# Inverse roots of the norms: from ScalarE and VectorE to powers on GpSimd

**Profile.** How to read it: one execution, slowest core, us unless ns; L and a number is a source line. 1 busy time by engine, 2 the same in 40 slices (tenths; PEclk the granted TensorE clock), 3 DMA queues, 4 the chain that set the end, 5 groups by cost and what they waited for, 6 DMA issues and landing times.

```text
span 307.9 us, 5189 instructions
## 1 busy us (share of the span) xinstructions
PE 242.1 (79%) x1293; PEld 191.8 (62%) x1293; DVE 215.7 (70%) x632; ACT 164.7 (53%) x356; POOL 161.9 (53%) x229
## 2 busy tenths in 40 slices
PE   0298899889998991856149669999999989899870
PEld 0265465556566861853049558998988978789420
DVE  3767999899998769375516798667756665656363
ACT  3588547464465475742226534665656555556362
POOL 5339999967534410047711757873644545454031
PEclk9999999999996897865558798999999999999996
DMA  6442233000000000001112113232121112101813
GB/s 188 131 138 69 71 104 104 0 0 0 2 1 0 2 0 0 0 30 53 54 40 49 61 47 115 72 88 53 46 55 54 52 38 61 28 27 36 263 45 103
DMA packets 22453, 17.55 MB, mean 57 GB/s; under 512 B 3055, under 2 KB 21288, under 8 KB 22424
## 3 DMA queue, kind: packets, MB, share of 16 engines
q1 hardware_dynamic: 19384, 12.33, 14.4%
q0 software_dynamic: 2272, 4.72, 4.5%
q10 hardware_dynamic: 768, 0.15, 0.2%
HBM read 10.82 MB, written 6.38 MB: 56 GB/s over the span
## 4 chain that ended last, share of the span: by engine, by line
PE 51%; DVE 18%; POOL 11%; issue 8%; ACT 5%; DMA 4%; SPq 2%; ACTq 0%; DVEq 0%; POOLq 0%
PE s_ps L1050 7%; PE o_ps L1113 6%; POOL rows L596 5%; PE b_ps L1197 4%; PE o_ps L1226 4%; PE b_ps L1198 3%; PE b_ps L1199 3%; PE a_ps L1201 2%; PE a_ps L1203 2%; PE a_ps L1202 2%; PE w_ps L1226 2%; POOL gu L574 2%; DVE state L866 2%; DVE stats L790 2%; POOL down L576 2%
## 5 line engine op out<-in xcount | busy, mean ns | idle before, releaser
L612 POOL DMA_INDIRECT yrows<-raw_down,dest x39 | 40.7, 1043 | 40.7 <-DVE raw_down L1026 31.3
L596 POOL DMA_INDIRECT rows<-xr,goes x32 | 31.1, 972 | 31.0 <-DVE goes L960 22.1
L1011 DVE TENSOR_TENSOR h<-h,b_ps 128x344 f32<-128x344 f32 x55 | 27.8, 509 | 23.4 <-ACT h L745 23.2
L745 ACT ACTIVATE h<-a_ps 128x344 f32<-128x344 f32 x55 | 25.1, 458 | 30.6 <-PE a_ps L1203 30.5
L585 POOL TENSOR_TENSOR qs<-state,kfqg 128x512 f32<-128x512 f32 x32 | 40.9, 1279 | 0.0
L1226 PE MATMUL o_ps<-down,ht_hi 115*128 (+3 forms) x114 | 35.4, 345 | 0.6 <-DVE raw_down L1026 0.5
L1113 PE MATMUL o_ps<-qs,pick_v 128*128 128x512 f32 x64 | 34.0, 618 | 1.1 <-POOL qs L585 1.1
L1015 DVE TENSOR_TENSOR ht_lo<-s_ps,ht_hi 115x384 fp32r<-115x384 f32 x52 | 28.8, 555 | 7.9 <-ACT ht_hi L631 6.0
L866 DVE TENSOR_TENSOR_SCAN state<-kfqg,carry,s_ps 128x512 f32<-128x512 f32 x24 | 30.7, 1280 | 0.8
L1050 PE MATMUL s_ps<-ident,h 128*115 128x128 f32 x156 | 27.5, 288 | 3.4 <-DVE xt_lo L1005 3.4
L631 ACT ACTIVATE ht_hi<-s_ps 115x384 fp32r<-115x384 f32 x52 | 25.5, 490 | 8.7 <-PE s_ps L1050 8.4
(11 more groups left out here) (250 smaller groups left out, 676.2 us busy)
## 6 DMA issues: line engine op xcount, KB each, us to landing
raw_gu<-rows SPq DMA_DIRECT2D x39, 66.0 KB, 1.9
kfqg<-yrows SPq DMA_DIRECT2D x4, 512.0 KB, 5.7
raw_down<-in_L_ffn_we_down SPq DMA_DIRECT2D x24, 57.5 KB
raw_gu<-in_L_ffn_we_gate SPq DMA_DIRECT2D x8, 172.0 KB
raw_gu<-in_L_ffn_we_up SPq DMA_DIRECT2D x8, 172.0 KB
x_res<-in_L_attn_x SPq DMA_DIRECT2D x4, 256.0 KB, 4.0
out<-x_res SPq DMA_DIRECT2D x3, 256.0 KB, 2.3
yrows<-raw_down,dest POOLq DMA_INDIRECT x39, 2.3
```

The lines of the kernel that those rows point to most:

```text
L596: nc.gpsimd.indirect_dma_start(rows, bass.IndirectOffsetOnAxis(ap=goes[:, a, k, i - lo:i - lo + 1], axis=0), xr[:, i, k, :], None).then_in ...
L612: nc.gpsimd.indirect_dma_start(yrows, bass.IndirectOffsetOnAxis(ap=dest[:, slot:slot + 1], axis=0), yb[:, slot, :], None).then_inc(y_store ...
L745: nc.scalar.activation(h[:, a % 2, :], home(name, "gate")[:, 0:FD], ACT.Silu).then_inc(silu_made, 1)
L1011: nc.vector.tensor_tensor(h[:, a % 2, :], h[:, a % 2, :], home(name, "up")[:, 0:FD], ALU.mult).then_inc(h_made, 1)
```

**Old kernel.**

- time, median of 3: 306.78 us (306.66 to 311.39)
- the profiled execution: its time, its span: 309.66 us, 307.9 us
- mean granted TensorE clock: 0.909 of full speed
- TensorE busy: 242.1 us (79%)
- VectorE busy: 215.7 us (70%)
- ScalarE busy: 164.7 us (53%)
- GpSimd busy: 161.9 us (53%)

**Computes.**

```python
x = L0_attn_x                                        # (1, 2048, 128)
x = x + _layernorm(attn(_layernorm(x)))
x = x + _layernorm(moe(_layernorm(x)))
# attn: q, k = silu(x Wq), silu(x Wk); v = x Wv; f, g = sigmoid of two low-rank products
#   scan over tokens, per head: S = f * S + k v ; o = q S
#   og = o * g; og = og * rsqrt(mean(og * og over the 8 of a head) + EPS); out = og * norm_weight @ Wo
# moe: softmax over 8 experts, the best 2 of each token, their weights scaled to a sum of 1;
#   y = sum of weight * (silu(x gate) * (x up)) down, 344 wide, plus one shared expert
```

**Patch.** Every square root on ScalarE and the reciprocal on VectorE that followed it are gone. GpSimd adds eps to the variance and raises the sum to the power -0.5, two instructions with a wait on a semaphore between them. For the head norm ScalarE still moves the sums out of PSUM, now with the eps added by an Identity activation, and GpSimd takes the power in place. The powers stand in GpSimd's program at the places that the steps have in ORDER. The warm-up root of the final norm (a 128x1 activation) is gone too.

```diff
--- before.py
+++ after.py
@@ -202,6 +202,7 @@
         marks = sb("marks", [1, NE, SLOTS])
         numbers = sb("numbers", [1, NDIS])
         eps = sb("eps", [P, 1])
+        minus_half = sb("minus_half", [P, 1])
         fill = sb("fill", [P, ROW])
         spare = sb("spare", [P, YB_RING])
         dest = sb("dest", [P, YB_RING], I32)
@@ -322,6 +323,7 @@
         expert_hi = sem("expert_hi")
         expert_lo = sem("expert_lo")
         step = sem("step")
+        var_held = sem("var_held")
 
         x_var = sem("x_var")
         x_root = sem("x_root")
@@ -523,6 +525,7 @@
             expert_at = {e: k for k, e in enumerate([NE] + list(range(NE)))}
             nc.gpsimd.memset(ident[:], 0.0)
             nc.gpsimd.memset(eps[:], EPS)
+            nc.gpsimd.memset(minus_half[:], -0.5)
             nc.gpsimd.memset(head_of[:], 1.0)
             nc.gpsimd.memset(head_rows[:], 1.0)
             nc.gpsimd.memset(lower[:], 1.0).then_inc(pool_const, 1)
@@ -567,7 +570,34 @@
             nc.gpsimd.iota(numbers[:], pattern=[[1, NDIS]], base=0, channel_multiplier=0,
                            allow_small_or_imprecise_dtypes=True).then_inc(constants, 1)
 
+            held = [0]
+
+            def inverse_root(dst, var, signal):
+
+                nc.gpsimd.tensor_scalar(dst, var, EPS, None, ALU.add).then_inc(var_held, 1)
+                held[0] += 1
+                pool.wait_ge(var_held, held[0])
+                nc.gpsimd.tensor_tensor(dst, dst, minus_half[:].to_broadcast([P, dst.shape[1]]), ALU.pow
+                                        ).then_inc(signal, 1)
+
             for kind, a, s in order:
+                if kind == "E" and s == 1:
+                    lo, hi = (0, 1) if a == 0 else (1, CHUNKS)
+                    pool.wait_ge(x_var, hi)
+                    inverse_root(x_rs[:, lo * TILES:hi * TILES], x_mom[:, lo * TILES:hi * TILES, 1], x_root)
+                if kind == "L" and s == 3:
+                    pool.wait_ge(root_made, a + 1)
+                    nc.gpsimd.tensor_tensor(rs64[:], rs64[:], minus_half[:].to_broadcast([P, TILES * HEADS]),
+                                            ALU.pow).then_inc(rs_made, 1)
+                if kind == "L" and s == 10:
+                    pool.wait_ge(a_var, a + 1)
+                    inverse_root(a_rs[:], a_mom[:, :, 1], a_root)
+                if kind == "L" and s == 12:
+                    pool.wait_ge(n_var, a + 1)
+                    inverse_root(n_rs[:], n_mom[:, :, 1], n_root)
+                if kind == "F" and s == 4:
+                    pool.wait_ge(f_var, a + 1)
+                    inverse_root(f_rs[:, chunk(a)], f_mom[:, chunk(a), 1], f_root)
                 if kind == "X" and s == 1:
                     k = expert_at[a] % 2
                     pool.wait_ge(expert_hi, expert_at[a] + 1)
@@ -630,16 +660,9 @@
             def copy(dst, src):
                 return nc.scalar.activation(dst, src, ACT.Copy)
 
-            def root(dst, src, scale=1.0):
-                return nc.scalar.activation(dst, src, ACT.Sqrt, scale=scale, bias=eps[0:src.shape[0], :])
-
             act.wait_ge(pool_const, 1)
             for kind, a, s in order:
                 if kind == "E":
-                    if s == 1:
-                        lo, hi = (0, 1) if a == 0 else (1, CHUNKS)
-                        act.wait_ge(x_var, hi)
-                        root(x_rs[:, lo * TILES:hi * TILES], x_mom[:, lo * TILES:hi * TILES, 1]).then_inc(x_root, 1)
                     if s == 3 and a > 0:
                         act.wait_ge(x_scaled, 2)
                         act.wait_ge(xn_turned, a)
@@ -698,17 +721,12 @@
                     if s == 2:
                         act.wait_ge(sq_summed, a + 1)
                         atleast(act, rs_turned, a)
-                        root(rs64[:], w_ps[:, 0:TILES * HEADS], (SCALE / 2) ** 2 / D).then_inc(root_made, 1)
+                        nc.scalar.activation(rs64[:], w_ps[:, 0:TILES * HEADS], ACT.Identity,
+                                             scale=(SCALE / 2) ** 2 / D, bias=eps[:]).then_inc(root_made, 1)
                     if s == 5:
                         act.wait_ge(rs_turned, a + 1)
                         atleast(act, rs_spread, a)
                         copy(rs_rows[:], w_ps[0:HEADS, :]).then_inc(rs_copied, 1)
-                    if s == 10:
-                        act.wait_ge(a_var, a + 1)
-                        root(a_rs[:], a_mom[:, :, 1]).then_inc(a_root, 1)
-                    if s == 12:
-                        act.wait_ge(n_var, a + 1)
-                        root(n_rs[:], n_mom[:, :, 1]).then_inc(n_root, 1)
                     if s == 14:
                         act.wait_ge(n_scaled, a + 1)
                         act.wait_ge(constants, 2)
@@ -759,12 +777,6 @@
                             nc.scalar.activation(yb[:, xi % YB_RING, :], home(name, "down")[:, 0:E], ACT.Copy,
                                                  scale=xg[:, xi % XG_RING, E:E + 1]).then_inc(y_high, 1)
                 if kind == "F":
-                    if s == 4:
-                        if a == 0:
-
-                            root(n_nb[:, 0:1], eps[:])
-                        act.wait_ge(f_var, a + 1)
-                        root(f_rs[:, chunk(a)], f_mom[:, chunk(a), 1]).then_inc(f_root, 1)
                     if s == 6:
                         act.wait_ge(f_scaled, a + 1)
                         for i in range(TILES):
@@ -839,7 +851,6 @@
                     if s == 2:
                         lo, hi = (0, TILES) if a == 0 else (TILES, NT)
                         dve.wait_ge(x_root, min(a, 1) + 1)
-                        link(nc.vector.reciprocal(x_rs[:, lo:hi], x_rs[:, lo:hi]))
                         nc.vector.scalar_tensor_tensor(x_nb[:, lo:hi], x_mom[:, lo:hi, 0], -1.0, x_rs[:, lo:hi],
                                                        ALU.mult, ALU.mult).then_inc(x_scaled, 1)
                     if s == 3 and a == 0:
@@ -873,9 +884,6 @@
                     nc.vector.scalar_tensor_tensor(og[:], kfqg[:, a % 2, 3, :], 1.0, o_ps[:], ALU.add,
                                                    ALU.mult).then_inc(og_made, 1)
                 if kind == "L":
-                    if s == 3:
-                        dve.wait_ge(root_made, a + 1)
-                        nc.vector.reciprocal(rs64[:], rs64[:]).then_inc(rs_made, 1)
                     if s == 7:
                         dve.wait_ge(rs_spread, a + 1)
                         nc.vector.scalar_tensor_tensor(on[:], og[:], norm_half[:], w_ps[:], ALU.mult,
@@ -885,7 +893,6 @@
                         moments(lambda i: w_tok[:, i, :], a_mom).then_inc(a_var, 1)
                     if s == 11:
                         dve.wait_ge(a_root, a + 1)
-                        link(nc.vector.reciprocal(a_rs[:], a_rs[:]))
                         nc.vector.scalar_tensor_tensor(a_sh[:, chunk(a)], a_mom[:, :, 0], -1.0, a_rs[:],
                                                        ALU.mult, ALU.mult)
                         for i in range(TILES):
@@ -896,7 +903,6 @@
                         moments(lambda i: x_res[:, a * TILES + i, :], n_mom).then_inc(n_var, 1)
                     if s == 13:
                         dve.wait_ge(n_root, a + 1)
-                        link(nc.vector.reciprocal(n_rs[:], n_rs[:]))
                         nc.vector.scalar_tensor_tensor(n_nb[:], n_mom[:, :, 0], -1.0, n_rs[:],
                                                        ALU.mult, ALU.mult).then_inc(n_scaled, 1)
                     if s == 17:
@@ -1033,7 +1039,6 @@
                                 ).then_inc(f_var, 1)
                     if s == 5:
                         dve.wait_ge(f_root, a + 1)
-                        link(nc.vector.reciprocal(f_rs[:, chunk(a)], f_rs[:, chunk(a)]))
                         link(nc.vector.scalar_tensor_tensor(f_nb[:, chunk(a)], f_mom[:, chunk(a), 0], -1.0,
                                                             f_rs[:, chunk(a)], ALU.mult, ALU.mult))
                         nc.vector.tensor_tensor(f_nb[:, chunk(a)], f_nb[:, chunk(a)], a_sh[:, chunk(a)],
```

**Outcome.** Run time went up by 23.1%.

The forecast was 321 us. The kernel with the change takes 379.69 us (median of 10 runs, 374.52 to 381.43), the kernel before 311.35 us beside it (306.31 to 313.87); the ratio is 1.231, 95% interval 1.222 to 1.240. (Ratios and intervals compare the fast runs of both kernels alone, so this one differs a little from the 1.219 of the two medians.) By the medians the change costs 68.3 us, by the spans of the two profiled executions 71.4 us; the time lies far above the forecast range of 314 to 330 us. The profiled execution took 381.05 us, its span is 379.3 us.

What follows compares the result with a forecast made beforehand. The prediction took the order of work, not an engine's rate, as the bound: 306.8 + 13 (queue) + 1 (added powers) - 1 (table loads) = 320, plus 1 for slower powers: 321 us, 8 times in 10 between 314 and 330.

Steps and rivals of the forecast that it cites:

- The cost of a power: Fourth chunk's head norm on GpSimd: an estimated 0.3 us per power, from products; 1 us more in all for slower powers.
- The queue behind the scatters: Fourth chunk: its roots wait on GpSimd behind sixteen scatters until about 154.3 us; routing product at 171.9 instead of 158.8, 13 us lost.
- That this delay stays, since TensorE is busy afterwards: After the fourth chunk's routing product TensorE is busy for nine tenths of the time, so the 13 us stay lost.
- The stretch ahead of the dispatch: Up to 62 us, where GpSimd is always busy, the added powers lose about 1 us.
- The table loads give next to nothing: ScalarE's 12 table loads of 1.28 us for the roots are mostly off the path; removing them gives back 1 us in all.
- the forecast's strongest way to end not slower: All twelve root table loads on ScalarE lay on the path, 15.4 us, which would give 304 us.

**Why the prediction was wrong.**

The main cause: a power on GpSimd costs 0.158 us per column of a tile, and the head norm has 64 columns, so each of its four powers took 10.5 us. Three times TensorE stood idle for most of such a power and waited for it (58.7 us in all four), and the fourth started only behind the sixteen scatters of the dispatch (its input was ready at 180.4 us, it started at 198.6). The kernel went from 311 to 380 us. With every power replaced by a product of the same size, at the same place and with the same waits, the kernel took 322.68 us: 57 of the 68 us go with the length of the operation. The trace of that kernel has the product at 0.297 us, that of the change the power at 10.51 us.

Point by point:

- **The cost of a power: the step that failed.** The forecast took 0.3 us for the power of 64 columns, worked out from products on the same engine, and allowed 1 us for powers slower than products. The product did take 0.297 us; the power took 10.5 us, 35 times as much. No row of the trace had a power, so the trace bounded nothing there, and the range of 16 us was far too narrow for a price that was taken from another operation. With products the loss was 11.3 us (322.68 against 311.36), and the forecast had added 14 us. That this time lies so near the forecast of 321 us is in part luck, as the forecast started from 306.8 us, 4.6 us below the median of the later runs. The Trainium skill, page GPSIMD Engine Reference, section 3.1, gives about 2.6 cycles per element for two-input arithmetic, by an estimate 2.2 ns at the 1.2 GHz that the page gives for the engine. The products here agree: (1.28 - 0.297) us over 448 more columns is 2.2 ns a column. The same section prices data-dependent branching at about 12 cycles per element, by an estimate 10 ns; the power's 158 ns a column lies far above both.
- **The queue behind the scatters: right in mechanism, and in size for a short operation.** The fourth chunk's inverse roots were forecast to start only after GpSimd's sixteen scatters, for a loss of 13 us. With products the stretch from the first scatter to the routing product took 37.3 us instead of 24.8, 12.5 us more. With the powers it took 49.3 us, 24.5 us more, since the long power comes on top. With all three roots of that chunk put back it took 24.6 us, and the kernel 353.18 us instead of 379.69.
- **That this delay stays, since TensorE is busy afterwards: right.** From the routing product to the end it was 149.1 us before and 150.9 to 152.9 us in every other kernel, and TensorE was busy for nine tenths of the stretch up to the final norm (118.3 of 130.3 us with the change).
- **The stretch ahead of the dispatch: wrong by size.** The forecast was 1 us for the added powers. The first scatter came 44.4 us later. From the root or the copy that feeds it to the end of the inverse root, the three head norms ahead took 33.1 us longer. The stretches behind them, up to the moments of the attention output, took 32.9 us in all instead of 23.7, so 9.2 us more: TensorE stood idle for most of each power and then worked at a granted clock of 0.77, 0.51 and 0.50, where before it worked at 1.00; two matrix products there took 2.07 us instead of 1.12. The 2.1 us left are the net of small gains and losses. With the head norm alone put back the first scatter came 6.0 us later than before, so the small powers (1.04 us each at 4 columns, with an add of 0.23 us and a handoff) do count.
- **The table loads give next to nothing: nothing that was measured speaks against it, but they were not priced alone.** 18 of 26 loads went, and ScalarE was busy 27 us less. In the kernel with products, which had none of the roots' loads either, the first scatter still came 2.1 us later than before; and ahead of nine of the twelve roots of the four chunks ScalarE had stood idle, waiting for their input and not for a table. So the forecast's strongest way to end not slower, 15.4 us of loads on the path and 304 us in all, finds no support either.

On the clock, TensorE stood still in the third power, for 10.5 us, and the granted clock was 0.50 when the power ended. It was 0.50 for the 10.3 us after it too, though TensorE was busy for nearly all of them, and 1.00 only from about 158 us. The Trainium skill, page TensorE: Matmul & The Clock Gate, Part 1, says that the gate lets through half of the pulses when TensorE has been idle and all of them when it has been busy. The granted 0.50 after the idle stretch and 1.00 later, after work, agree.

**What to carry to other kernels.**

An operation is priced by its own row, on its own engine, in its own size: where no row has it, the range must be as wide as the ignorance, or one instruction of it is measured first. A long operation that the other engines wait for costs more than its length: here it also took TensorE's clock down for the work behind it, 9.2 us in three chunks. Before work is moved to an engine, read what stands ahead of it in that engine's program: here even operations of 0.2 to 0.3 us lost 12.5 us behind sixteen scatters. Busy time taken off an engine that nobody waits for (27 us of ScalarE) bought nothing here that showed in the time.

**What the runs showed of the hardware that was not expected.**

A power of float32 on GpSimd takes 1.04 us for 4 columns on 128 partitions, 2.30 for 12 and 10.51 for 64, a straight line of 0.158 us a column on a base of about 0.4 us; only the exponent -0.5 was measured. A product of 64 columns takes 0.297 us. For the same inverse root a square root of 64 columns on ScalarE took 0.31 us and a reciprocal on VectorE 0.54 us.

A scatter of token rows holds GpSimd for 0.97 us, and the next one starts 0.30 us after it: sixteen of them held it from 134.0 to 154.3 us before the change.

A table load on ScalarE took 1.283 us in every kernel.
